# Gelus of a feed-forward step at once from SBUF, its norm's factors on GpSimd, and attention weights weighed four pieces at a time

### Which function is being tuned?

```python
# branch 1: 16 heads of 16 columns, all 4096 keys for each row
attn = einsum('bqhd,bkhd->bhqk', q, k)
sq = attn * attn
w = sq / (qn + kn - 2.0 * sq + EPS)          # qn, kn: squared norms of q and k
w = softmax(w, axis=-1)
out = einsum('bhqk,bkhd->bqhd', w, v) @ wo + bo

# branch 2: two layers over windows of 128 rows (32 windows a layer)
h = shift_token(x)                            # the second half of the columns comes from the row before
q, k, v = split(h @ wqkv)                     # 8 heads of 64
q, k = rotary_xpos(l2norm(q) * qs, l2norm(k) * ks)
x = x + local_attention(q, k, v) @ wo         # own window and the one before
h = shift_token(x)
h = (h - mu) / sqrt(var + 1e-05) * lg + lb
a, g = split(h @ w1 + b1)                     # 682 columns each
x = x + (a * gelu(g, approximate=False)) @ w2 + b2
```

### What was edited?

1. The weighing of values by turned weights is done for four pieces at every fourth step, not for two at every second; the buffers of turned weights go from 6 to 8.
2. The two bf16 parts of a row's maximum lie in a zeroed 128 x 128 tile and are transposed at full width; ScalarE copies 128 x 128, not 2 x 128.
3. The feed-forward norm's reciprocal root and mean factor go from VectorE to GpSimd, with a clamp of the sums of squares.
4. The six gates are copied with their bias into SBUF as they come, and two Gelu instructions (128 x 640 and 42 x 128) work on them there. All gates come before all ups, and the order and slots of branch 2 are set anew. The turned and the hidden tiles lie in the score tile of the local attention.

```diff
-NPT = 6
+NPT = 8
+BATCH = 4
...
-            "mp": [sb(f"top_parts{i}", [P, 2], BF16) for i in range(2)],
+            "mp": [sb(f"top_parts{i}", [P, P], BF16) for i in range(2)],
...
-        pe.matmul(out[0:2, 0:P], t["mp"][n % 2][:, :], t["ident16"][:, :], start=True, stop=True).then_inc(s["filled"], 1)
+        pe.matmul(out[:, 0:P], t["mp"][n % 2][:, :], t["ident16"][:, :], start=True, stop=True).then_inc(s["filled"], 1)
...
-        if piece(st - WEIGH) and (st - WEIGH) % 2:
-            weigh(*piece(st - WEIGH - 1))
-            weigh(*piece(st - WEIGH))
+        if piece(st - WEIGH) and (st - WEIGH) % BATCH == BATCH - 1:
+            for m in range(st - WEIGH - BATCH + 1, st - WEIGH + 1):
+                weigh(*piece(m))
...
-        act.activation(t["mrow"][n % 2][0:2, :], bank(("M", n))[0:2, 0:P], ACT.Copy).then_inc(s["emptied"], 1)
+        act.activation(t["mrow"][n % 2][:, :], bank(("M", n))[:, 0:P], ACT.Copy).then_inc(s["emptied"], 1)
...
-PE_SIMS, PE_S_TURN, PE_PV, PE_O_TURN, PE_WO, PE_SHIFT = (28, 36), (42, 46), (50, 52), 56, 58, 62
-PE_H_TURN, PE_GATES, PE_EARLY, PE_LATE, PE_DOWN = 5, (8, 10), (12, 13), (16, 18), (21, 22)
-ACT_XT, ACT_K, ACT_Q, ACT_V, ACT_QT, ACT_KT = 1, 5, 7, 9, 21, 25
-ACT_EXPS, ACT_ST, ACT_OT, ACT_NORM, ACT_HT, ACT_GELU = ((32, 33), (40, 41)), (43, 47), 57, 3, 6, 14
-DVE_SSQ, DVE_TOPS, DVE_SUMS, DVE_SCALE, DVE_X1 = 12, (32, 40), 45, 56, 62
-DVE_STATS, DVE_GATE_EARLY, DVE_GATE_LATE, DVE_X2 = 2, 20, 21, 26
-POOL_SEAM, POOL_ROPE, POOL_NORMS, POOL_Q, POOL_K = 0, 4, (13, 14), (15, 16, 17), (18, 19, 20, 21)
-SP_LOAD, SP_QKV, SP_WO, SP_MLP, SP_STORE = 0, 14, 60, 26, 28
+PE_X_TURN, PE_K_DOT, PE_Q_DOT, PE_V_DOT, PE_Q_TURN, PE_K_TURN = 0, 4, 8, 16, 23, 25
+PE_SIMS, PE_S_TURN, PE_PV, PE_O_TURN, PE_WO = (28, 36), (44, 48), (52, 54), 58, 60
+PE_SHIFT, PE_H_TURN, PE_GATES, PE_LAST_GATES, PE_UP, PE_LAST_UP, PE_DOWN = 1, 9, (11, 12), 14, 16, 20, (21, 24)
+ACT_XT, ACT_K, ACT_Q, ACT_V, ACT_QT, ACT_KT = 1, 5, 9, 18, 24, 26
+ACT_EXPS, ACT_ST, ACT_OT = ((32, 33), (40, 41)), (45, 49), 59
+ACT_NORM, ACT_HT, ACT_GATES, ACT_LAST_GATES, ACT_GELU = 7, 10, 13, 15, 16
+DVE_SSQ, DVE_TOPS, DVE_SUMS, DVE_SCALE, DVE_X1 = 13, (32, 40), 45, 58, 63
+DVE_STATS, DVE_GATE, DVE_LAST_GATE, DVE_X2 = 4, 20, 22, 27
+POOL_SEAM, POOL_ROPE, POOL_NORMS, POOL_Q, POOL_K = 0, 2, (14, 15), (16, 17, 18), (19, 20, 21, 22)
+POOL_FACTORS = 5
...
+    f["hT"], f["full"] = f["s"][:, 0, :].rearrange("p (c n) -> p c n", n=P), f["s"][:, 1:4, :].rearrange("p a n -> p (a n)")
+    f["hh"] = [f["full"][:, q * P:(q + 1) * P] for q in range(FULL)] + [f["last"][:, :]]
...
+    def last_gates(j):
+        pe.wait_ge(s["gates_kept"], NFC * j + PER)
+        for q in range(PER, NFC):
+            mm = up(ps[1], q - PER, 1, q)
+        mm.then_inc(s["last_gates"], 1)
+
+    def all_up(j):
+
+        pe.wait_ge(s["gates_kept"], NFC * (j + 1))
+        for q in range(PER):
+            mm = up(ps[1], q, 0, q)
+        mm.then_inc(s["up"], 1)
+
+    def last_up(j):
+        if j + 1 < NWIN:
...
         for q in range(PER, NFC):
-            mm = up(ps[0], q - PER + 2 * (1 - part), part, q)
...
+            mm = up(ps[0], q - PER, 0, q)
+        mm.then_inc(s["last_up"], 1)
 
     def down(j, half):
 
-        if half == 0:
-            pe.wait_ge(s["gated"], NFC * (j + 1))
+        pe.wait_ge(s["gated"], NFC * j + (NFC if half else PER))
...
+    def keep_gates(j, q0, q1):
+
+        if q0 == 0:
+            act.wait_ge(s["gates"], j + 1)
+            if j:
+                act.wait_ge(s["down"], j)
+        else:
+            act.wait_ge(s["last_gates"], j + 1)
+        for q in range(q0, q1):
+            mc = FC[q][1]
+            act.activation(f["hh"][q][0:mc, :], ps[1][0:mc, (q - q0) * P:(q - q0 + 1) * P], ACT.Identity,
+                           bias=f["b1"][0:mc, 1, q:q + 1]).then_inc(s["gates_kept"], 1)
+
     def gelu(j):
-        act.wait_ge(s["gates"], j + 1)
-        if j:
-            act.wait_ge(s["down"], j)
-        for q, (c0, mc) in enumerate(FC):
-            src = ps[1][0:mc, q * P:(q + 1) * P] if q < PER else ps[0][0:mc, (q - PER) * P:(q - PER + 1) * P]
-            act.activation(f["hh"][0:mc, q, :], src, ACT.Gelu, bias=f["b1"][0:mc, 1, q:q + 1]).then_inc(s["gelu"], 1)
+        act.wait_ge(s["gates_kept"], NFC * (j + 1))
+        act.activation(f["full"][:, 0:FULL * P], f["full"][:, 0:FULL * P], ACT.Gelu).then_inc(s["gelu"], 1)
+        act.activation(f["last"][0:REST, :], f["last"][0:REST, :], ACT.Gelu).then_inc(s["gelu"], 1)
...
-        dve.wait_ge(s["sq_sums"], 2 * i + 1)
-        dve.tensor_scalar(f["ssq"][:, :], f["ssq"][:, :], 1e-24, None, ALU.max).then_inc(s["sq_sums"], 1)
...
-        dve.tensor_scalar(f["mv"][:, 1:2], f["mv"][:, 1:2], EPS, -0.5, ALU.add, ALU.mult).then_inc(s["ln_rstd"], 1)
-        newton(dve, f["lr"][:, :], f["mv"][:, 1:2], f["lt"][:, :], s["ln_rstd"], ROOT_OPS * j + 1)
-        dve.wait_ge(s["ln_rstd"], ROOT_OPS * (j + 1))
-        dve.scalar_tensor_tensor(out=f["lm"][:, :], in0=f["mv"][:, 0:1], scalar=-1.0, in1=f["lr"][:, :],
-                                 op0=ALU.mult, op1=ALU.mult).then_inc(s["ln_mean"], 1)
+        dve.tensor_scalar(f["mv"][:, 1:2], f["mv"][:, 1:2], EPS, None, ALU.add).then_inc(s["ln_var"], 1)
...
+    def gate_first(j):
+        dve.wait_ge(s["gelu"], 2 * j + 1)
+        dve.wait_ge(s["up"], j + 1)
         for q in range(PER):
             gate(ps[1], q, q)
+
+    def gate_last(j):
+        dve.wait_ge(s["gelu"], 2 * j + 2)
+        dve.wait_ge(s["last_up"], j + 1)
+        for q in range(PER, NFC):
+            gate(ps[0], q - PER, q)
...
+            pool.tensor_scalar(f["ssq"][:, :], f["ssq"][:, :], 1e-24, None, ALU.max).then_inc(s["ssq"], 1)
+            pool.wait_ge(s["ssq"], i + 1)
...
+    def norm_factors(j):
+
+        pool.wait_ge(s["ln_var"], j + 1)
+        if j:
+            pool.wait_ge(s["normed"], j)
+        rsqrt_guess(pool, f["lr"][:, :], f["mv"][:, 1:2], s["ln_rstd"], RSQRT_OPS * j)
+        rsqrt_rounds(pool, f["lr"][:, :], f["mv"][:, 1:2], f["lt"][:, :], s["ln_rstd"], RSQRT_OPS * j, range(3))
+        pool.wait_ge(s["ln_rstd"], RSQRT_OPS * (j + 1))
+        pool.tensor_scalar(f["lm"][:, :], f["mv"][:, 0:1], -1.0, f["lr"][:, :], ALU.mult,
+                           ALU.mult).then_inc(s["ln_mean"], 1)
+
...
+        if j is not None and slot == POOL_FACTORS:
+            norm_factors(j)
```

More of the change, by code:

```diff
@@ L791, in split_top @@
         dve.wait_ge(s["top"], 4 * n + 4)
+        if n == 0:
+            dve.wait_ge(s["consts_set"], 1)
         if n >= 2:
@@ L855, in pool_attend @@
     pool.memset(t["pole"][:, :], POLE * SHRINK)
-    for row in t["mrow"]:
-        pool.memset(row[:, :], 0.0)
+    for parts in t["mp"]:
+        pool.memset(parts[:, :], 0.0)
     pool.memset(t["minus"][:, :], 0.0).then_inc(s["consts_set"], 1)
@@ L917, in ffn_tensors @@
          "st": sb("ln_stats", [P, 2, 6]), "mv": sb("ln_mv", [P, 2]), "lr": sb("ln_rstd", [P, 1]),
[L918 to L919 removed]
+         "lm": sb("ln_mean", [P, 1]), "hn": sb("hn", [P, D]), "last": sb("hidden_last", [P, P]), "x2": [sb(f"x2_{i}", [P, D]) for i in range(2)],
          "ps": [ctx.enter_context(nc.psum_tensor(f"second_ps{i}", [P, G], F32)) for i in range(2)]}
@@ L928 @@
 FFN_SEMS = """w_qkv w_wo w_mlp x_in0 x_in1 stored0 stored1
[L929 to L932, removed]
+    x_turned q_dot k_dot v_dot qk_turned sims s_turned weighed o_turned proj shifted h_turned gates last_gates up last_up down
+    xT qk_squared v_copied qk_T exps s_T o_T normed h_T gates_kept gelu
+    sq_sums ssq rinv tops neg_top rs_inv o_scaled x1 ln_stats ln_agg ln_var ln_rstd ln_mean gated x2
+    consts_set seam roped q_rot k_rot"""
 CONSTS_SET = 8
+Q_STEPS, K_STEPS = 3, 4
 def window(i):
@@ L1146, in out_proj, with shift @@
         mm.then_inc(s["proj"], 1)
[L1148 to L1152, removed]
+    def shift(j):
+        w = window(j)[1]
+        pe.wait_ge(s["x1"], j + 1)
+        mm = pe.matmul(ps[1][:, 0:P], f["down1"][:, :], f["x1"][j % 2][:, P:D], start=True, stop=(w == 0))
         if w:
-            mm = pe.matmul(ps[1][:, 0:P], f["corner"][:, :], f["x1"][(i + 1) % 2][:, P:D], start=False, stop=True)
+            mm = pe.matmul(ps[1][:, 0:P], f["corner"][:, :], f["x1"][(j + 1) % 2][:, P:D], start=False, stop=True)
         mm.then_inc(s["shifted"], 1)
@@ L1177, in gates @@
         for q in (2 * half, 2 * half + 1):
-            up(ps[1], q, 1, q)
-    def early(j, part):
-        if part and j + 1 < NWIN:
+            mm = up(ps[1], q, 1, q)
+        if half:
+            mm.then_inc(s["gates"], 1)
+    def last_gates(j):
[10 more added lines that the diff above has]
+        if j + 1 < NWIN:
             pe.wait_ge(s["v_copied"], j + 2)
         for q in range(PER, NFC):
-            mm = up(ps[0], q - PER + 2 * (1 - part), part, q)
-        if part == 0:
-            mm.then_inc(s["gates"], 1)
-    def late(j, half):
-        if half == 0:
[L1191 to L1195, removed]
+            mm = up(ps[0], q - PER, 0, q)
```

(42 more changed lines are left out.)

38 lines of the change are left out of this document (19 added, 19 removed).

### What did one profiled run look like?

The page is one execution under the profiler, slowest core; times in us unless marked ns, Lnnn a source line. Parts: engine busy times, 40 slices in busy tenths (PEclk is TensorE's granted clock), DMA queues, the critical chain, the costliest instruction groups (busy, mean ns, idle before and its releaser), DMA issues.

```text
span 8790.8 us, 190984 instructions
## 1 busy us (share of the span) xinstructions
PE 7742.5 (88%) x70400; PEld 5049.2 (57%) x70400; DVE 7896.9 (90%) x12807; ACT 6636.0 (75%) x13687; POOL 6995.4 (80%) x5886
## 2 busy tenths in 40 slices
PE   5588989999998898899898889889988988999898
PEld 3245555565555555555555556555555655555555
DVE  7589999999998998999899999989999999999996
ACT  3377777777787787787777778878877777877775
POOL 4388888888788888888878878878888888888785
PEclk7689999999999999999999999999999999999999
DMA  3600000000000000000000000000000000000002
GB/s 87 164 25 6 16 6 15 7 6 15 7 14 7 15 7 6 15 7 14 7 16 25 6 15 7 14 7 6 14 7 15 7 14 6 7 14 7 8 6 82
DMA packets 311177, 160.69 MB, mean 18 GB/s; under 512 B 219534, under 2 KB 305124, under 8 KB 308196
## 3 DMA queue, kind: packets, MB, share of 16 engines
q1 hardware_dynamic: 310244, 148.46, 6.1%
HBM read 85.48 MB, written 62.91 MB: 17 GB/s over the span
## 4 chain that ended last, share of the span: by engine, by line
PE 36%; DVE 34%; issue 17%; ACT 10%; POOL 2%; DMA 0%; DVEq 0%; SPq 0%; ACTq 0%; POOLq 0%
DVE weights L785 13%; PE rotating_ps L645 9%; DVE inverse_ps L775 8%; PE out_ps L660 5%; PE second_ps L1166 5%; PE rotating_ps L631 4%; PE rotating_ps L649 4%; PE second_ps L1049 3%; DVE inverse_ps L766 3%; ACT weights_T L716 2%; PE second_ps L1203 2%; ACT weights L699 2%; DVE f_ln_tmp L94 2%; DVE f_ln_tmp L92 1%; DVE f_ln_rstd L96 1%
## 5 line engine op out<-in xcount | busy, mean ns | idle before, releaser
L716 ACT ACTIVATE weights_T<-rotating_ps 128x512 f32<-128x512 f32 x4096 | 2454.7, 599 | 1310.6 <-PE rotating_ps L649 1282.7
L847 POOL TENSOR_TENSOR pair<-weights 128x1024 f32<-128x1024 f32 x1024 | 2420.7, 2364 | 1000.2 <-ACT weights L707 369.4
L699 ACT ACTIVATE weights<-rotating_ps,score_unit 128x512 f32<-128x512 f32 x4096 | 2827.7, 691 | 37.1 <-PE rotating_ps L631 37.0
L645 PE MATMUL rotating_ps<-ident,weights 128*128 128x128 f32 x16384 | 2661.6, 286 | 131.3 <-ACT weights_T L716 98.0
L645 PEld LDWEIGHTS rotating_ps<-ident,weights 128*128 128x128 f32 x16384 | 1866.7, 145 | 810.2 <-ACT weights_T L716 312.3
L631 PE MATMUL rotating_ps<-k_stack,q_stack 128*128 128x512 bf16 x4096 | 1607.7, 393 | 563.2 <-ACT weights_T L716 536.8
L758 DVE RECIPROCAL inverse_ps<-oct 128x256 f32<-128x256 f32 x1024 | 1802.5, 1760 | 193.5 <-POOL oct L853 109.9
L785 DVE CUSTOM_DVE_ANT_1 weights<-weights,inverse_ps,row_top 128x1024 f32<-128x1024 f32 x1536 | 1902.4, 1239 | 13.7
L841 POOL TENSOR_SCALAR weights<-weights 128x1536 f32<-128x1536 f32 x1024 | 1512.6, 1477 | 221.8 <-ACT weights L699 143.3
L649 PE MATMUL rotating_ps<-top_row,minus_ones 128*128 128x512 bf16 x4096 | 1576.7, 385 | 0.0
L775 DVE TENSOR_TENSOR inverse_ps<-inverse_ps,pair 128x512 f32<-128x512 f32 x2048 | 1428.2, 697 | 127.4 <-DVE row_top L785 2.7
(11 more groups left out here) (208 smaller groups left out, 8205.9 us busy)
## 6 DMA issues: line engine op xcount, KB each, us to landing
scratch_qstack<-part SPq DMA_DIRECT2D x128, 128.0 KB
scratch_kstack<-part SPq DMA_DIRECT2D x128, 128.0 KB
k_stack<-scratch_kstack SPq DMA_DIRECT2D x16, 1024.0 KB, 5.1
q_stack<-scratch_qstack SPq DMA_DIRECT2D x512, 32.0 KB, 1.8
scratch_values<-values SPq DMA_DIRECT2D x16, 512.0 KB, 7.4
head_values<-scratch_values SPq DMA_DIRECT2D x16, 512.0 KB, 5.9
f_rope_in<-in_rope SPq DMA_DIRECT2D x64, 128.0 KB, 2.2
x_tiles<-in_x SPq DMA_DIRECT2D x8, 512.0 KB, 7.5
```

What stands on the lines that cost most here:

```text
L645: pe.matmul(out[:, j * P:(j + 1) * P], w[n % NW][:, c * P:(c + 1) * P], const["ident"][:, :], start=(j == 0), stop=False, is_transpose=Tru ...
L699: act.activation(w[n % NW][:, j * G:(j + 1) * G], bank(("S", 8 * n + j))[:, :], ACT.Square, scale=keep["unit"][:, tile, h:h + 1]).then_inc ...
L716: act.activation(pt[m % NPT][:, :], bank(("T", m))[:, :], ACT.Exp).then_inc(s["emptied"], 1)
L847: pool.tensor_tensor(pair[:, :], d[:, 0:Q2], d[:, Q2:HALF], ALU.mult).then_inc(s["pairs"], 1)
```

### How long did it take before?

| | before |
|---|---|
| median of 3 runs | 8752.94 us |
| the profiled execution's own time | 8792.55 us |
| its span | 8790.8 us |
| TensorE (PE) busy | 7742.5 us, 88% |
| VectorE (DVE) busy | 7896.9 us, 90% |
| GpSimd (POOL) busy | 6995.4 us, 80% |
| ScalarE (ACT) busy | 6636.0 us, 75% |
| mean granted TensorE clock | 0.949 of full speed |
| chain that ended last | PE 36%, DVE 34%, issue 17%, ACT 10%, POOL 2% |

### What happened to the run time?

Faster: a run takes 3.2% less time than it did.

The changed kernel takes 8472.45 us (median of 4 runs, 8463.95 to 8476.8), the kernel before beside it 8752.44 us (4 runs). The ratio is 0.9678, 95% interval 0.9662 to 0.9695: 280 us or 3.2% faster, where 8240 us was forecast. Measured again beside the experiments, the changed kernel took 8472.34 us (8470.03 to 8475.32). The kernel before repeats less well: beside the experiments its medians were 8787.39 us (8 runs, 8742.76 to 8798.1) and 8777.4 us (7 runs). So changed kernels are compared here with each other by their times, and with the kernel before by the ratio on one chip. The profiled execution of the kernel before took 8792.55 us, 40 us over its median, and that of the changed kernel 8463.95 us: what the traces show per window adds up to 329 us and not to 280.

What follows compares the result with a forecast made beforehand. The prediction took VectorE to bound the kernel, TensorE close behind. Of up to 10.7 us a window from VectorE it expected 8, held back by weighing bursts and ScalarE's new waits: 64 x 8 = 512 us, so 8240 us, 8090 to 8460.

Steps and rivals of the forecast that it cites:

- 6.2 + 1.5 us of chain and clamp a window: VectorE at the norm: Newton chain costs 6.2 us a window; guess, mean factor and clamp an estimated 1.5 us more.
- most of the 3.0 us for which it waited before the gates: VectorE's 3.0 us a window of waiting for TensorE before the gates; all gates before all ups should end most.
- All of it lies on the path, since VectorE has little other idle time.: The up to 10.7 us a window that VectorE could give back was all claimed to lie on the path.
- GpSimd "stays below" with 110 us a window: GpSimd takes on some 15 small instructions, 4 us a window, stands at 110 us and stays below.
- Half as many switches to the weighing lower TensorE's floor of 116 us.: TensorE before the weighing matmuls: 9 us a window of weight-load idle, a third of it counted as saved.
- The rival, that ScalarE would wait longer for a late norm, 8850 us.: GpSimd starts norm factors late, ScalarE stalls 10 us a window, not 4.2: 8850 us; slower given 0.05.
- 8 us a window, times 64, off the median of 8753 us.: Whole kernel: windows of about 121 us, 8 us shorter, 64 x 8 = 512 us, so 8240 us.

### Why was the prediction right in its direction and wrong in its size?

The forecast was 8240 us, 8090 to 8460; the kernel took 8472 us, against 8752 us before: 280 us gained, not 512.

**The main cause of the outcome.** The norm's Newton chain left VectorE for GpSimd. With the chain alone put back on VectorE the changed kernel took 8644 us and not 8472, so it carries 172 us; where values are weighed by pairs and maxima turned narrow, it carries 224 us (8683 to 8459 us). The order of the feed-forward part and the Gelus from SBUF, with the clamp, alone carry 95 us against 8777 us of the kernel before on the same chip. There the four steps around the gates are 3.3 us a window shorter and the four around the norm 1.9 us, and three other stretches take 4.0 us back; which of the parts does what wasn't tried. Weighing by fours with wide maxima carries the 38 us between (8683 to 8644 us), and nothing once the chain is on GpSimd. The rest of the expected gain was lost because the path went over to GpSimd: the chain of work that ended last lies on it for 36.5 of a window's 124 us, against 1.4 us before. With 2.7 us a window of GpSimd's rotation left out, the kernel took 8306 us, 166 us or 2.6 us a window less; about 1 us of the 2.6 is a small product on VectorE that then meets GpSimd's instructions less.

- *VectorE gives back 6.2 + 1.5 us of chain and clamp a window.* Right: its busy time fell by 7.1 us a window, and the four steps around the norm went from 15.0 to 7.5 us. The difference is a small product of maxima and norms that stayed on VectorE and costs 0.7 us a window more.
- *It also gives back most of the 3.0 us for which it waited before the gates.* Wrong in the changed kernel, where the wait is still 2.3 us. With the chain still on VectorE it was 31.6/44.2 = 0.7 us: VectorE, freed of the chain, comes earlier to ups that don't.
- *"All of it lies on the path, since VectorE has little other idle time."* This is the step that failed. Put back, the chain costs VectorE 5.5 us of busy time a window (117.0 against 111.4 us), but the window only 2.9 us: about half of it lay on the path (3.6 of 5.4 us where values are weighed by pairs). VectorE's idle time was small (9.9 us a window with the chain put back, 12.4 us without it) because its chain let GpSimd get ahead: GpSimd idles 20.5 us a window with the chain on VectorE and 15.1 us without. VectorE's wait for GpSimd's products of eight denominators went from 1.1 us a window in the kernel before to 2.5 us with the order, the slots and the Gelus alone and 3.3 us with the chain gone, and its whole idle time from 10.8 to 12.4 us, where the forecast had it fall by 3. Of the 7.54 + 2.75 us that two stretches of the window lost, three later ones took 5.2 us back.
- *GpSimd "stays below" with 110 us a window.* Right as a mean (108.8 us), wrong as a judgement. Its work is bunched: the rotations of q and k fall into slots 14 to 22, and GpSimd was busy 31.72 of 34 us there before the change too, when the path still ran over TensorE. What goes to it near that stretch counts: without the twelve small instructions of the Newton rounds, 2.3 us a window, the kernel took 8365 us, 108 us or 1.7 us a window less.
- *Half as many switches to the weighing lower TensorE's floor of 116 us.* Right for TensorE (109.6 us, and the issue idle before those loads fell from 403 to 158 us), but it brought no time in the changed kernel: with weighing by pairs and narrow maxima TensorE had 305 us of matmuls more to do and the kernel took 8459 us.
- *The rival, that ScalarE would wait longer for a late norm, 8850 us.* It did not come: ScalarE's wait fell from 4.2 to 0.8 us a window. GpSimd did come late, but for VectorE.
- *8 us a window, times 64, off the median of 8753 us.* The windows were read in an execution of 8793 us. Between the two profiled executions the gain is 329 us, 5.1 us a window. So some 40 us of the missing 232 us belong to the spread of the kernel before, and the rest to the steps above.

### What carries over to other kernels?

A mean busy time doesn't say which engine binds. Cut the period into stretches and look in each for the engine without gaps. Where two have none, as TensorE and GpSimd here with 31.8 and 31.7 of 34 us, the chain that ended last tells them apart. Work taken from an engine pays only in its own stretches, and what stands in the next one decides how much is given back. When two engines hold different stretches of one period, a chain moved from one to the other should land well clear of the other's full stretch. That wasn't tried here beyond leaving out the twelve small instructions just ahead of it. Read the small instructions' durations against what the neighbouring engine runs: here the same product cost 783 ns on one engine and 189 ns on the other.

### What did the runs show of the hardware?

A VectorE instruction on one column with two SBUF inputs took from 159 to 2218 ns (median 161, mean 783 for one line), and the long ones ended with the GpSimd instruction they had met: in the three groups of the chain 286 of 576 took more than 0.4 us, and each ended within 0.02 us of the end of a GpSimd instruction. On GpSimd the same product took 189 ns, never over 192 ns in 135 times. The product of maxima and norms (128 x 4, both inputs in SBUF) that stayed on VectorE went from 579 to 935 ns though nothing of it was changed. Of its 128 runs 28 took more than 0.4 us before and 63 after, and each of these ended within 0.03 us of the end of a GpSimd instruction; with less rotation on GpSimd the mean was 420 ns. The page "SBUF — State Buffer" of the Trainium skill, section "SBUF: two separate sides", calls the pair of ports that VectorE and GpSimd share an exclusive lock for the whole instruction; these durations agree with it.

In one kernel of this case (the Gelus from SBUF, the order and the slots alone) the mean granted TensorE clock was 0.81 of full speed, so partly at the lower of its two levels, in four steps in which TensorE stood idle for 3.6 us. With the whole change it was 1.00 there. The steps took 6.88 and 6.85 us: the lower clock cost nothing there.
